# Score banks opened by their own first matmuls, and the tower's last layer in column tiles

## The edit

The zero operand and the two clearing matmuls of a tile are gone; the wait on the exponentials stays where they stood. The first scores of a tile (the first pair of halves, all four row groups, both banks) carry the start flag in their place. Layer 3 of a block no longer makes one row of 512 outputs, but four column tiles of 32 columns each, with the weight column repeated 32 times, each on a quarter (128) of the block's samples; ScalarE copies 128x128 in place of 1x512, and four transfers, one for each quarter, store the output. VectorE spreads the weight column once at the start.

```diff
-        zeros = sb("zeros", [P, HALF], BF16)
+        w3_wide = sb("w3_wide", [P, H2 // P, UNITS])
...
-        y_row = low_flat[0:1, 0:B]
+        y_rows = low_flat[:, 0:B // Q]
...
-            sp.dma_start(y.rearrange("b one -> one b"), y_row).then_inc(y_stored, 16)
-            sp.wait_ge(y_stored, 16)
+            for q in range(Q):
+                sp.dma_start(y.rearrange("(k q b) one -> q k (b one)", q=Q, b=P)[q:q + 1],
+                             y_rows[UNITS * q:UNITS * q + 1].rearrange("one (k b) -> one k b", b=P)
+                             ).then_inc(y_stored, 16)
+            sp.wait_ge(y_stored, 16 * Q)
...
-                    act.activation(y_row[0:1, blk * BLOCK:(blk + 1) * BLOCK], bank[0:1], ACT.Copy
+                    act.activation(y_rows[:, blk * P:(blk + 1) * P], bank[:, 0:P], ACT.Copy
...
-            dve.memset(zeros[:], 0.0).then_inc(onehot_made, 1)
...
+            dve.tensor_copy(w3_wide[:], bass.AP(w3_sb[:].tensor, w3_sb[:].offset,
+                                                [w3_sb[:].ap[0], [1, H2 // P], [0, UNITS]])).then_inc(w3_spread, 1)
...
-            def score(n, k):
+            def score(n, k, first=False):
...
-                                             start=False, stop=False, skip_group_check=True)
+                                             start=first and pair == 0, stop=False, skip_group_check=True)
...
-            def clear_scores(t):
-                positive(pe, exp_ready, t)
-                for h in range(2):
-                    pe.matmul(scores[:, h, 0:HALF], zeros[:, 0:P], zeros[:], start=True, stop=False,
-                              skip_group_check=True)
...
-                        clear_scores(t)
+                        positive(pe, exp_ready, t)
...
-                        score(n - 1, 1 - k)
+                        score(n - 1, 1 - k, first=head and k == 1)
...
+                    pe.wait_ge(w3_spread, 1)
...
-                        last = pe.matmul(bank[0:1], w3_sb[:, j:j + 1], h2[:, j, :],
-                                         start=(j == 0), stop=(j == L2 - 1))
+                        for q in range(Q):
+                            last = pe.matmul(bank[UNITS * q:UNITS * (q + 1), 0:P], w3_wide[:, j, :],
+                                             h2[:, j, P * q:P * (q + 1)], start=(j == 0), stop=(j == L2 - 1))
```

More of the change, by code:

```diff
@@ L228, in build @@
         w1_added = sem("w1_added")
+        w3_spread = sem("w3_spread")
         l1_product = sem("l1_product")
@@ L286, in build @@
         G_STEPS = 6
-        ONEHOTS = 2 + Q
+        ONEHOTS = 1 + Q
         block = ctx.enter_context(nc.Block())
```

## The program it belongs to

```python
inner = x[:, row] * x[:, col]                                  # 2048 x 528 x 128
fm = relu(einsum('bpd,ad->bpa', inner, attn_W) + attn_b)
scores = einsum('ba,bpa->bp', gnn_feature, fm)                 # 2048 x 528
attn = softmax(scores, axis=1)
attn_output = einsum('bp,bpd->bd', attn, inner) * 100.0
h = concatenate([gnn_feature, attn_output, gnn_feature], axis=1)
h = maximum(h @ W_top1 + b_top1, 0.0)                          # 384 -> 512
h = maximum(h @ W_top2 + b_top2, 0.0)                          # 512 -> 256
y = h @ W_top3                                                 # 256 -> 1
```

## Where the time went without the edit

| | |
|---|---|
| time, median of 3 runs | 2381.94 us (2381.39 to 2383.88) |
| profiled execution | 2384.79 us, span 2383.0 us, granted clock 0.994 |
| PE busy | 2338.4 us (98%) |
| DVE busy | 2157.5 us (91%) |
| ACT busy | 1730.6 us (73%) |
| chain that ended last | PE 95%, POOL 3%, issue 1%, DMA 1% |
| zeroing, L773 | 32 matmuls, bf16, 128x264 |
| layer 3, L866 | 16 matmuls, 128x512, one output row |
| copy of layer 3's output, L542 | 4 of 1x512 |
| ACT copy of 128x256, L489 | 390 ns each |

### One profiled run, no edit

How to read it: one execution, slowest core, us unless ns; L and a number is a source line. 1 busy time by engine, 2 the same in 40 slices (tenths; PEclk the granted TensorE clock), 3 DMA queues, 4 the chain that set the end, 5 groups by cost and what they waited for, 6 DMA issues and landing times.

```text
span 2383.0 us, 98933 instructions
## 1 busy us (share of the span) xinstructions
PE 2338.4 (98%) x40250; PEld 1383.5 (58%) x40250; DVE 2157.5 (91%) x2078; ACT 1730.6 (73%) x2603; POOL 1110.9 (47%) x538
## 2 busy tenths in 40 slices
PE   6979999999999999999999999999999999999999
PEld 2545565655566556556655565665656556566554
DVE  4969999999999999999999999999999999999983
ACT  2757777777777777777777777777777777777762
POOL 7878818175380826538083562808447181000000
PEclk8989999999999999999999999999999999999999
DMA  5123222131222313223221322223132221212103
GB/s 184 46 71 99 66 80 74 35 112 46 83 76 67 81 39 103 56 76 81 67 72 49 99 59 74 71 70 80 48 98 55 79 74 40 87 29 69 38 15 89
DMA packets 236606, 169.20 MB, mean 71 GB/s; under 512 B 86305, under 2 KB 217889, under 8 KB 235425
## 3 DMA queue, kind: packets, MB, share of 16 engines
q1 hardware_dynamic: 219298, 128.51, 17.9%
q0 software_dynamic: 16896, 34.64, 5.8%
HBM read 115.88 MB, written 47.19 MB: 68 GB/s over the span
## 4 chain that ended last, share of the span: by engine, by line
PE 95%; POOL 3%; issue 1%; DMA 1%; DVE 0%; ACT 0%; SPq 0%; POOLq 0%; ACTq 0%; DVEq 0%
PE raw L753 74%; PE scores L765 10%; PE raw L731 5%; POOL x_b L413 3%; PE raw L720 1%; PE raw L861 1%; PE raw L825 1%; PE raw L857 1%; PE raw L816 0%; PE raw L866 0%; DMA high<-in_r_gnn_feature 0%; PE raw L721 0%; PE scores L731 0%; PE scores L773 0%; PE raw L811 0%
## 5 line engine op out<-in xcount | busy, mean ns | idle before, releaser
L753 PE MATMUL raw<-products,attn_wt 128*32 128x264 f32 x32768 | 1853.0, 387 | 8.6 <-DVE products L591 4.6
L753 PEld LDWEIGHTS raw<-products,attn_wt 128*32 128x32 f32 x32768 | 1066.8, 110 | 771.5 <-issue 11.1
L413 POOL DMA_INDIRECT x_b<-in_tbl,ids_sb x528 | 1104.9, 2093 | 865.0 <-DMA ids_sb<-in_ids 705.7
L591 DVE TENSOR_TENSOR products<-xt 128x2112 f32 (+1 forms) x512 | 1204.9, 2353 | 12.1 <-issue 7.2
L457 ACT ACTIVATE high<-raw,g_shift,g_size 128x528 f32<-128x528 f32 x1024 | 810.5, 792 | 287.9 <-PE raw L753 274.1
L457 ACT ACTIVATE low<-raw,bias 128x528 f32<-128x528 f32 x1024 | 717.6, 701 | 246.2 <-PE raw L753 242.5
L609 DVE SCALAR_TENSOR_TENSOR high<-low,g_low,high 128x528 f32<-128x528 f32 x1024 | 750.5, 766 | 106.8 <-ACT high L457 105.0
L765 PE MATMUL scores<-high,sign_col 128*32 128x264 f32 x4096 | 256.1, 391 | 1.9 <-DVE high L609 1.9
L765 PEld LDWEIGHTS scores<-high,sign_col 128*32 128x32 f32 x4096 | 120.8, 110 | 85.4 <-issue 7.3
L731 PEld LDWEIGHTS raw<-w_rows,x_mix 64*128 64x128 f32 x1968 | 119.4, 187 | 53.9 <-ACT low L457 28.5
L731 PE MATMUL raw<-w_rows,x_mix 64*128 64x64 f32 x1968 | 136.4, 278 | 0.0
(11 more groups left out here) (59 smaller groups left out, 289.2 us busy)
## 6 DMA issues: line engine op xcount, KB each, us to landing
x_mix<-x_scratch SPq DMA_DIRECT2D x128, 256.0 KB
x_turn<-x_scratch SPq DMA_DIRECT2D x120, 256.0 KB
x_scratch<-x_b SPq DMA_DIRECT2D x32, 896.0 KB, 5.0
x_b<-in_tbl,ids_sb POOLq DMA_INDIRECT x528, 2.5
weights_scratch<-folded SPq DMA_DIRECT2D x16, 512.0 KB, 4.6
w_rows<-weights_scratch SPq DMA_DIRECT2D x64, 128.0 KB
x_scratch<-x_b SPq DMA_DIRECT2D x16, 256.0 KB, 6.0
layer_scratch<-xt SPq DMA_DIRECT2D x1, 3072.0 KB, 8.8
```

Source lines behind the costliest of these rows:

```text
L413: pool.indirect_dma_start(x_b[:, f, :], None, tables[f], bass.IndirectOffsetOnAxis(ap=ids_sb[:, f:f + 1], axis=0)).then_inc(gathered[part] ...
L591: dve.tensor_tensor(products[parity][:].rearrange("p (q s i) -> p q s i", q=Q, i=F), left, right, ALU.mult).then_inc(products_ready, 1)
L753: last = pe.matmul(raw[UNITS * q:UNITS * (q + 1), at_ring + c, 0:HALF], attn_wt[:, UNITS * w:UNITS * (w + 1)], products[j][:, at:at + HALF ...
```

## A guess before measuring

TensorE was taken to bound the kernel from the tiles to the last layer. Zeroing 5.3 us plus layer 3 slots 1.4 less 0.2 at the end made 6.5 us off 2381.94: 2375.5 us, range 2373.3 to 2378.5.

## On the chip

Change in run time: +0.31%.

The kernel after takes 2388.65 us (median of 11 runs, 2387.36 to 2390.95) against 2381.5 us in the same comparison: a ratio of 1.0031 with a 95% interval of 1.0023 to 1.0039, so 5.5 to 9.3 us slower. The profiled execution took 2387.93 us, its span 2386.1 us.

A forecast was written before the change was run, and what follows sets the result against it.

The forecast's parts named there:

- What is taken from TensorE's queue should be taken from the time.: Start of the tiles to last layer: TensorE, 95% of the chain, hardly waits, so work removed shortens the time; 6.5 us.
- 0.33 us for each zeroing, 5.3 us.: At the head of each of 16 tiles: removing the zeroing ahead of the scores gives back 0.33 us, 5.3 us.
- The wait for the exponentials of the tile before: At the head of a tile: this wait, kept in place, never showed, so the full 0.33 us is gained.
- Narrow layer 3 and four stores, 1.2 us together.: In the tower and at the end: 1.4 us from three layer 3 slots, the end even or 0.2 worse.
- the middle and the last of the four runs of layer 3: Tower: 16 narrow matmuls take 1.04 us in place of 1.81, about 0.8 us less in each of these two.
- the copy: At the end of the tower: copying 128 columns in place of 512 saves some 0.3 us.
- the two ahead of layer 2: Two layer 3 slots in the tower: layer 2 waits for ScalarE's last relu, so only 0.28 us each.
- The four stores and their landing: At the kernel's end: four stores for one, at 0.57 us each for larger ones, cost 1.3 us for three more.
- The strongest way to end slower, opening scores in narrow tiles that go one after another, 2388 us.: Tile heads: each bank's groups serialize, 0.4 us for each of 32 banks, 12.8 us; slower by over 0.2% had chance 0.04.
- That the jump back itself was no longer foreseen, wherever the loop lies: Follow-up rival at the loop's jumps back: five gaps of 2.5 us remain wherever the head lies, 2388.7 us; no chance given.
- That layer 3 or its stores cost the time: Follow-up rival in the tower and at the end: these alone would give 2386 us or more; no chance given.
- That only the head's distance to its block's end counts: Follow-up theory at the loop's head: moving it to slot 80 removes the five gaps, about 2375.3 us; no chance given.

## Review

### Why the prediction was wrong

The prediction was 2375.5 us, 6.5 us faster; the kernel became 7.15 us slower (2388.65 against 2381.5).

**The main cause.** Taking the zeroing out took 8 instructions out of TensorE's program ahead of the tile loop, and the loop's first instruction moved from the start of a block of instructions to 23 instructions ahead of a block's end (TensorE's program is brought in by blocks of 256 instructions). From then on TensorE stopped 2.1 to 2.2 us at each of the loop's five jumps back, after the 10th matmul of the iteration, waiting for the block behind: in each stop the trace has a transfer of 16384 bytes of instructions, and TensorE went on 1.2 to 1.6 us after it had ended. Counted from the starts of matmuls a stop cost 2.7 to 2.8 us. With the stops the loop took 1696.9 us; with eight idle instructions put back ahead of it, and all of the change left in, it took 1683.2, and the kernel was faster than before (0.9983, 0.997 to 0.9996). The 13.7 us between the two are more than all that the change gives: 3.6 us in the loop (1686.8 to 1683.2), 1.3 in the tiles outside it, counted at 0.33 a zeroing, and 1.2 in the tower. Whole times fix that gain less well: they show 1.5 us (1.0 to 7.1) with the eight instructions put back and 6.6 (2.4 to 10.9) with the loop's head set by hand to the start of a block. The other way round, the old kernel with nothing but its loop's head moved to the same place took 2399.76 us, 1.0079 of before.

**"What is taken from TensorE's queue should be taken from the time."** This is the step that failed: the prediction had no term for waits that the shorter program would add. TensorE's work shrank by 9.5 us, and its five new stops cost 13.7. The profile before said "issue 1%" and showed no stop at the jumps back, so that hardly anything on the chain seemed to wait; but that held only for the place at which the loop lay. The trace before did hold a sign: one stop of 1.60 us for "issue", just behind the loop's end.

**0.33 us for each zeroing, 5.3 us.** Right. An iteration of two tiles without a stop takes 280.5 us in place of 281.1: 0.3 us a zeroing. The wait for the exponentials of the tile before, kept where it was, did not show.

**Narrow layer 3 and four stores, 1.2 us together.** The sum was right by luck, for two of its terms were off and cancelled. The matmuls of a block took 0.57 to 0.68 us and not 1.0, so the middle and the last of the four runs of layer 3 gave 1.2 us each in place of 0.8; the copy gave 0.3 as forecast; the two ahead of layer 2 gave 0.3 each, as forecast, since ScalarE's relu ends last there. The four stores and their landing took 4.2 us to the end of the span against 1.9 for one: 2.3 more, not 1.3. From the tower's first matmul to the end it is 63.2 us against 64.4. With layer 3 and its stores alone the kernel took 2379.38 us, 0.999 of before.

**The strongest way to end slower, opening scores in narrow tiles that go one after another, 2388 us.** The time was hit by chance and the mechanism was wrong: the opening scores take 1.92 us like the others, an iteration without a stop became 0.6 us shorter and not longer, and the time went with the place of the loop.

**Rivals.** That the jump back itself was no longer foreseen, wherever the loop lies, falls with the runs that moved the stop: to the 26th matmul with the loop's head 56 instructions ahead of a block's end, and away altogether with the head at a block's start. That layer 3 or its stores cost the time falls with the run that had them alone (2379.38 us, no stop at a jump back). That only the head's distance to its block's end counts fell too: with the head 176 instructions ahead of it the kernel took 2394.65 us, because the closing branch then stood 20 instructions into its block and TensorE stopped 3.3 to 3.6 us at the jump.

**Still open.** The head's number fell by 8 and its slot by 23 places round the block, so something pads the program ahead of such a head; the runs show the two places, not the rule. The DMA share was 0.89 to 1.00 in 4 us ahead of some of the jumps. The packets of instructions at the stops took 0.9 to 1.4 us each, with a median of 1.0 to 1.1 over the whole runs, so they were not much slower in themselves; whether other transfers delay their start was not tried.

### What to carry to other kernels

A change of instruction count in or ahead of a long hardware loop is also a change of where the loop lies, and on the bounding engine that can be worth more than the change: here 13.7 us against about 6. Before judging such an edit, compare the lengths of iterations and count matmuls from the jump back to the first stop put down to "issue"; if the stops come a fixed number of instructions behind the head, move the head to the start of a block (here by the loop's `head_slot`, or by idle instructions ahead of it), see that the closing branch stands late in its own, and measure the edit again. Judged as first measured, a sound edit would have been thrown away.

### What the runs showed of the hardware

Slot is the place, 0 to 255, of an instruction in its block of 256; the loop's head is its first instruction, and the branch that closes it stands 10436 instructions on in the kernel after.

- A jump back needs two blocks in time, the head's and the one behind it. With the head at slots 233 and 200 the stop came where its block ended, after 23 and 56 instructions; at 80 and 0, with 176 and 256 instructions to go, there was none behind the head. At the 0.0275 us that an instruction takes here (8 in 0.22 us), the second block came some 2.7 to 2.9 us after the jump (56 x 0.0275 + 1.17 and 23 x 0.0275 + 2.23), an estimate from these rows. The Trainium skill, "Advanced Engine Details and Errata", section "ISA Cache", says that only two such lines of 256 instructions are held; the kernel after agrees, with the branch's block and the head's at hand and the third missing.
- The traces show the transfer of that second block in every kernel, with stops or without. At a jump back it begins 0.3 to 1.2 us after the iteration's first matmul; with the head at a block's start, TensorE has 256 instructions, an estimated 7.0 us of work (256 x 0.0275), to cover it. TensorE went on 1.2 to 1.6 us after the packet had ended in all 22 stops of the eight traces at which the next block was missing, and 1.7 to 2.0 us after it in the ten at which the head's own was.
- The head's own block comes late if the branch stands early in its block: 3.3 to 3.6 us of stop with the branch at slot 20, 0.4 to 0.5 at slot 140 (2.6 at one jump of five), none at 173 (the kernel after) or 196 (head at slot 0). As an estimate it is there some 4 us after the branch's block is entered (20 x 0.0275 + 3.3 and 140 x 0.0275 + 0.47).
- Such a stop can cost the clock: after TensorE had stood for 3.6 of 4 us the granted clock of the next 4 us was 0.58. The length shown for the stop does not decide alone: after one of 2.3 us (old kernel, head at slot 233) the clock fell too, to 0.64, and after one of 2.4 in the same run it stayed at 1.00, as it did after the stops of about 2.1 us in the kernel after.
- Loops that jump back without a stop (head at a block's start) stopped once when they ended, 1.2 to 1.6 us, some 26 to 29 matmuls on, where the branch's block ends. The kernel after, with 83 instructions left there, did not, but a longer way is no safeguard: with the head at slot 200 and 116 instructions left TensorE stopped 1.44 us, after the 57th matmul.
